# Twenty-nine narrow filler matmuls in place of six wide ones in a fused attention and feed-forward kernel

## The chip, the cores and the metric

The kernel runs on one core of a Trainium2 chip. The metric is the device time of one execution in microseconds (us). The float32 inputs lie in the chip's memory. TensorE (PE) does matmuls, VectorE (DVE), ScalarE (ACT) and GpSimd (POOL) do the elementwise work, and SyncE (SP) issues most DMAs.

## The reference

There are 8 sequences of 256 tokens with 128 features, 16 heads of 64, and a feed-forward part with 512 hidden units and ternary weights. Both parts read the same plain layer norm `xn`; attention norms it once more with weight and bias.

```python
def quantize(W):
    gamma = mean(abs(W))
    return clip(round(W / (gamma + 1e-5)), -1, 1)

xn = layernorm(x)                      # no weight or bias
xh = layernorm(xn) * ln_w + ln_b
q, k, v = (einsum('bsd,hde->bshe', xh, W) + b for W, b in ...)
scores = where(causal, einsum('bqhe,bkhe->bhqk', q, k) / 8, -inf)
z = einsum('bhqk,bkhe->bqhe', softmax(scores), v)
attn = einsum('bqhe,hed->bqd', z, W_o) + b_o
ffn = relu(xn @ quantize(W1).T + b1) @ quantize(W2).T + b2
out = x + attn + ffn
```

## The kernel before

One sequence is one batch step, and the steps of neighbouring batches interleave. Heads are worked on in 8 pairs. For a pair, `pr` projects q and k of both heads into one bank of `m_ps`, ScalarE moves them to `qk` with the bias, `s` makes the scores in `s_ps` (two alternating buffers, so `s6` waits until the exponentials of pair 4 have left its buffer), VectorE masks them and takes the maxima (`m`, L597), ScalarE takes the exponentials (`e`, L485 and L487), GpSimd divides by the sums, VectorE turns 32x32 blocks, and DMAs regroup the turned blocks into `pT` for the matmuls of `z`.

The order of the work on every engine is written out by hand, as strings of step names: `PE_HEAD` for batches 0 and 1 and the start of batch 2, `PE_PLAN` for the middle and `PE_TAIL` for the last. In `pr0+:2` the plus is the next batch and 2 is the bank of `m_ps`. `before_it` walks the PE list and notes for every step which step used its bank last; `wait_taken` makes TensorE wait until that one's result has been fetched. An engine works strictly through its own list and waits on semaphores for the others.

The head of the kernel: VectorE sets `ones` (L551) and, when the first tokens have landed, takes the statistics. GpSimd makes the scales, VectorE writes `xh_cur`, and TensorE turns it in the step `xb` (L933). VectorE makes `x2T` from that (L663), and `pr0` and `pr1` project it (L777). The step `xn` (L945) turns `xn_cur`, which GpSimd writes at L388. Then come the first scores `s0` and `s1`.

Fillers are matmuls of `ones` with `ones` whose result nobody reads. `stay_busy(n, into)` issues n of them (L727). TensorE starts with `BUSY[0]` of them as soon as `ones` is set, and issues `BUSY[1]` behind `xb`. A step kind `wk` exists that issues fillers at any place of a list; no list of this version uses it. `output_bias` (step `bo`, L889) makes 8 matmuls with 64 moving columns.

Of the kernel before, what the change touches and what calls it, by code (L numbers as in the profile page):

```python
# [10 lines left out]
P = 128  # L11
B, S, D = 8, 256, 128
H, E = 16, 64
# [31 lines left out]

BUSY = (5, 1)
PE_HEAD = ("xb:0 pr0:0 pr1:3 xn:2 s0 s1 v0:3 pr2:1 pr3:2 v1:3 s2 v2:1 s3 pr4:3 ta:0 pr5:2 pr6:1 s4 pr7:3 v3:0 "
           "xh+:1 f0:2 s5 s6 pr0+:0 bo:2 f1:1 pr1+:3 s7 xn+:0 z0:1 s0+ pr2+:3 pr3+:2 pr4+:0 s1+ pr5+:1 z1:3 s2+ "  # L50
           "z2:2 s3+ pr6+:0 oa:3 f0+:1 s4+ z3:0 s5+ v0+:1 v1+:2 pr7+:0 ob v2+:1 v3+:2 xh++:3 f1+:0 s6+ s7+ z0+:1 "
           "pr0++:0 pr1++:2 pr2++:3 xn++:0 pr3++:1 s0++")
PE_PLAN = ("z1-:2 s1 pr4:3 v0:0 pr5:2 v1:1 pr6:3 s2 s3 oa-:2 f0:3 z2-:1 z3-:0 s4 s5 pr7:1 v2:3 ob- v3:3 xh+:0 "
           "f1:2 s6 s7 z0:0 pr0+:1 pr1+:2 pr2+:3 pr3+:1 xn+:0 s0+")
PE_TAIL = ("pr4:2 s1 z1-:3 v0:0 s2 pr5:1 pr6:0 s3 z2-:2 s4 pr7:3 s5 z3-:1 oa-:0 f0:3 s6 s7 f1:1 v1:3 v2:2 v3:1 "
# [64 lines left out]
def attention_ffn_kernel(nc, x, xT, w_q, w_k, w_v, w_o, w1T_in, w2T_in, columns, outT):  # L120
# [3 lines left out]
    with ctx:  # L124
        def sb(name, shape, dt=F32):
            return ctx.enter_context(nc.sbuf_tensor(name, shape, dt))

        def sem(name):
            return ctx.enter_context(nc.semaphore(name))

        ident = sb("ident", [P, P])
        ones = sb("ones", [P, S])
        causal = sb("causal", [P, S])
        causal_first = sb("causal_first", [P, P])

# [13 lines left out]
        abs_sum = sb("abs_sum", [P, 2])  # L149
# [44 lines left out]
        s_ps = ctx.enter_context(nc.psum_tensor("s_ps", [P, 2, 2, 512], F32))  # L194
# [13 lines left out]
        abs_total = sem("abs_total")  # L208
# [71 lines left out]
        def bank(kind, index, b):  # L280
            return m_ps[:, BANK[kind, index, b], :]
# [439 lines left out]
        def _(pe):  # L721
            pe.wait_ge(ones_set, 1)

            def stay_busy(n, into):

                for _ in range(n):
                    nc.tensor.matmul(into, ones[:, 0:P], ones[:, :], start=True, stop=True)  # L727

            stay_busy(BUSY[0], s_ps[:, 1, 1, 0:S])
            pe.wait_ge(ident_set, 1)  # L730

            def wait_taken(step):

                if BEFORE[step] is None:
                    return
                kind, index, b = BEFORE[step]
                if kind == "pr":
                    wait(pe, qk_ready, PAIRS * b + index + 1)
                elif kind == "v":
                    wait(pe, v_done, 4 * b + index + 1)  # L740
                elif kind == "z":
                    wait(pe, z_lo, PAIRS // 2 * b + index + 1)
                elif kind == "tw":
                    pe.wait_ge(last_wide, index - PAIRS + 3)
                elif kind == "tn":
                    pe.wait_ge(last_narrow, 1)
                elif kind == "bo":
                    pe.wait_ge(out_bias_ready, 1)
                elif kind == "f":
                    wait(pe, f_done, 2 * b + index + 1)  # L750
                elif kind == "oa":
                    wait(pe, o_done, b + 1)
                elif kind == "xb":
                    wait(pe, x2_raw_first, 1)
                elif kind == "xh":
                    wait(pe, x2_raw, b)
                elif kind == "xn":
                    wait(pe, xn_lo, b + 1)
                elif kind == "ta":
                    pe.wait_ge(thr_ready, 1)  # L760
# [7 lines left out]
            def project(b, pair):  # L768

                if pair == 0:  # L770
                    wait_low_input(b)
                cols = slice(pair * P, pair * P + P)
                for n, kind in enumerate("qk"):
                    dst = halves("pr", pair, b)[:, n, :]
                    if b == 0:
                        wait_weights_of_pair(n, pair)
                        last = nc.tensor.matmul(dst, raw[kind][:, cols], x2T[:, :], start=True, stop=True)  # L777
                        continue
                    if b == 1 and pair % (PAIRS // 2) == 0:
                        pe.wait_ge(w_lo_done[2 * (pair // (PAIRS // 2)) + n], 1)  # L780
                    nc.tensor.matmul(dst, wlo[kind][:, cols], x2T_hi[:, :], start=True, stop=False)  # L781
                    nc.tensor.matmul(dst, whi[kind][:, cols], x2T_hi[:, :], start=False, stop=False)  # L782
                    last = nc.tensor.matmul(dst, whi[kind][:, cols], x2T_lo[:, :], start=False, stop=True)  # L783
                last.then_inc(pr_psd, 1)
# [6 lines left out]
            def values(b, n):  # L791
                half, t = divmod(n, TILES)
                if n == 0:
                    wait_low_input(b)
                toks, dst = slice(t * P, t * P + P), bank("v", n, b)
                if b == 0:
                    wait_weights(pe, 4 + half)
                    nc.tensor.matmul(dst, x2T[:, toks], raw["v"][:, HALF[half]], start=True, stop=True).then_inc(v_psd, 1)
                    return
                if b == 1:  # L800
                    pe.wait_ge(w_lo_done[4 + half], 1)
                nc.tensor.matmul(dst, x2T_lo[:, toks], whi["v"][:, HALF[half]], start=True, stop=False)
                nc.tensor.matmul(dst, x2T_hi[:, toks], wlo["v"][:, HALF[half]], start=False, stop=False)
                nc.tensor.matmul(dst, x2T_hi[:, toks], whi["v"][:, HALF[half]], start=False, stop=True).then_inc(v_psd, 1)  # L804
# [63 lines left out]
            def turn_wide(pair):  # L868
                wait_divided(pair)
                dst = halves("tw", pair, B - 1)  # L870
                for h in range(2):
                    nc.tensor.transpose(dst[:, h, 0:P], ordered(pair, h)[:, 0:P], ident[:, :])
                    last = nc.tensor.transpose(dst[:, h, P:S], ordered(pair, h)[:, P:S], ident[:, :])
                last.then_inc(last_wide_psd, 1)
# [18 lines left out]
            def hidden(b, n):  # L893
                if b == 0:
                    pe.wait_ge(tern_ready, 1)
                if n == 0:
                    wait(pe, xn_lo, b + 1)
                for half in range(2):
                    c, dst = 2 * n + half, halves("f", n, b)[:, half, :]
                    nc.tensor.matmul(dst, w1T[:, c, :], xnT_lo[:, :], start=True, stop=False)  # L900
                    last = nc.tensor.matmul(dst, w1T[:, c, :], xnT_hi[:, :], start=False, stop=True)
                last.then_inc(f_psd, 1)
# [44 lines left out]

            def total_ffn():
                pe.wait_ge(abs_ready, 1)
                nc.tensor.matmul(bank("ta", 0, 0)[:, 0:2], ones[:, 0:P], abs_sum[:, :], start=True, stop=True).then_inc(abs_total, 1)  # L950

            for kind, index, b, at in PE_STEPS:
                if at is not None:
                    wait_taken((kind, index, b))
                if kind == "pr":
                    project(b, index)
                elif kind == "v":
                    values(b, index)
                elif kind == "s":
                    scores(b, index)  # L960
                elif kind == "z":
                    heads(b, index)
                elif kind == "f":
                    hidden(b, index)
                elif kind == "oa":
                    first_output(b)
                elif kind == "ob":
                    last_output(b, slice(2, 3 if b == B - 1 else 4))
                elif kind == "oc":
                    last_output(b, slice(3, 4))  # L970
                elif kind == "tw":
                    turn_wide(index)
                elif kind == "tn":
                    turn_narrow()
                elif kind == "bo":
                    output_bias()
                elif kind == "xh":
                    turn_heads_input(b)
                elif kind == "xb":
                    turn_first_heads_input(kind)  # L980
                    stay_busy(BUSY[1], s_ps[:, 1, 1, 0:S])
                elif kind == "xn":
                    turn_hidden_input(b)
                elif kind == "wk":
                    stay_busy(index, bank(kind, index, b)[:, 0:S])
                else:
                    total_ffn()

# [36 lines left out]
```

## Time and profile before

| | |
|---|---|
| median of 3 runs | 228.21 us (227.57 to 228.99) |
| profiled execution, its own time | 227.57 us |
| its span, first to last instruction | 225.8 us |
| busy PE / DVE / ACT / POOL | 216.5 / 201.5 / 195.4 / 184.8 us |
| fillers L727 | 12 matmul records, 12 weight loads |

The profiled execution is one of the three runs. Busy time of PE is modelled from pipelined matmuls, so the starts of its records tell more than their lengths. A float32 matmul of the program is two records in the profile, each with its own weight load. The clock column gives the granted TensorE clock as a share of full speed.

### The profile page before, as it was taken

The page shows a single profiled execution, that of the slowest core. Times are in us where ns is not written, and L with a number is a line of the kernel's source. Part 1 is how long each engine was busy: PE and PEld are TensorE (multiplying, and loading weights), DVE is VectorE, ACT ScalarE, POOL GpSimd, SP SyncE. Part 2 cuts the span into 40 slices and gives each one's busy share as a digit, 9 for nine tenths or more (in the row PEclk, how much of TensorE's full clock was granted, in tenths as well). Part 3 has the DMA queues.
Part 4 walks back from the last instruction along what each step waited for, and adds up shares of the span by engine and source line. Part 5 has one row for each costly group of instructions (what it writes and reads, how often), then busy time and mean ns, then how long its engine had stood idle before and what let it go on. Part 6 is the DMA issues. An engine that isn't in the chain of part 4 may idle for free.

```text
span 225.8 us, 7611 instructions
## 1 busy us (share of the span) xinstructions
PE 216.5 (96%) x2646; PEld 182.9 (81%) x2646; DVE 201.5 (89%) x776; ACT 195.4 (87%) x733; POOL 184.8 (82%) x363
## 2 busy tenths in 40 slices
PE   7899799899999999999999998999999999999995
PEld 5667688788789888888889887988889889779874
DVE  3499979999999999989999999899999999999961
ACT  0899999987897999979998999979999799998850
POOL 5789999999967968997889978899789978987800
PEclk9999999999999999999999999999999999999999
DMA  5980576634667555735766465646756456848810
GB/s 155 300 247 3 116 167 141 140 66 126 142 139 142 119 117 137 154 104 149 165 142 142 104 131 133 144 103 142 172 127 169 73 137 134 180 105 192 207 41 23
DMA packets 24022, 30.66 MB, mean 136 GB/s; under 512 B 2608, under 2 KB 23088, under 8 KB 23984
## 3 DMA queue, kind: packets, MB, share of 16 engines
q1 hardware_dynamic: 23840, 30.16, 56.9%
q8 instruction: 21, 0.34, 0.6%
q14 instruction: 17, 0.14, 0.2%
q10 hardware_dynamic: 144, 0.02, 0.0%
HBM read 4.73 MB, written 1.05 MB: 26 GB/s over the span
## 4 chain that ended last, share of the span: by engine, by line
PE 41%; POOL 20%; ACT 15%; DVE 12%; DMA 6%; issue 2%; SPq 2%; POOLq 0%; DVEq 0%
PE s_ps L816 8%; PE m_ps L854 7%; POOL prob L309 5%; ACT prob L485 5%; DMA pT<-blocks 4%; POOL prob L308 4%; ACT prob L487 4%; DVE s_ps L597 4%; PE m_ps L781 4%; DVE blocks L610 4%; POOL xn_cur L388 3%; PE m_ps L858 3%; PE m_ps L782 3%; PE m_ps L783 3%; ACT qk L474 2%
## 5 line engine op out<-in xcount | busy, mean ns | idle before, releaser
L485 ACT ACTIVATE prob<-s_ps,neg_max 128x256 f32<-128x256 f32 x128 | 69.3, 541 | 10.5 <-DVE neg_max L597 10.3
L597 DVE CUSTOM_DVE_ANT_0 s_ps<-s_ps,causal 128x256 f32<-128x256 f32 x128 | 54.7, 427 | 8.3 <-PE s_ps L816 8.1
L309 POOL TENSOR_SCALAR prob<-prob,inv_sum 128x256 f32<-128x256 f32 x126 | 61.6, 489 | 0.0
L610 DVE STREAM_TRANSPOSE blocks<-prob 128x768 f32<-128x768 f32 x62 | 58.8, 962 | 0.8 <-POOL prob L309 0.3
L308 POOL TENSOR_SCALAR prob<-prob,inv_sum 128x128 f32<-128x128 f32 x126 | 48.1, 382 | 13.4 <-DVE inv_sum L604 13.3
L487 ACT ACTIVATE prob<-s_ps,neg_max 128x128 f32<-128x128 f32 x128 | 55.4, 433 | 0.0
L816 PE MATMUL s_ps<-qk 64*64 64x64 f32 (+2 forms) x1280 | 46.7, 278 | 0.8 <-ACT prob L487 0.7
L816 PEld LDWEIGHTS s_ps<-qk 64*64 64x64 f32 x1280 | 39.1, 132 | 9.7 <-issue 4.7
L854 PE MATMUL m_ps<-pT,v 128*64 128x256 f32 x256 | 40.0, 388 | 2.5 <-DMA pT<-blocks 2.5
L597 DVE CUSTOM_DVE_ANT_0 s_ps<-s_ps,causal_first 128x128 f32<-128x128 f32 x128 | 42.3, 331 | 0.0
L474 ACT ACTIVATE qk<-m_ps,vecs 128x256 f32<-128x256 f32 x64 | 34.9, 546 | 2.0 <-PE m_ps L783 1.6
L597 DVE DVE_READ_ACCUMULATOR2_ANT neg_max<- 128x1 f32 x256 | 36.1, 141 | 0.0
L476 ACT ACTIVATE qk<-m_ps,vecs 128x256 f32<-128x256 f32 x64 | 35.3, 553 | 0.0
L487 ACT ACTIVATION_READ_ACCUMULATOR prob<-s_ps,neg_max 128x1 f32 x128 | 34.6, 270 | 0.0
L485 ACT ACTIVATION_READ_ACCUMULATOR prob<-s_ps,neg_max 128x1 f32 x128 | 33.7, 263 | 0.0
L858 PEld LDWEIGHTS m_ps<-pT,v 128*64 128x64 f32 x256 | 19.1, 137 | 8.5
L858 PE MATMUL m_ps<-pT,v 128*64 128x128 f32 x256 | 25.2, 273 | 0.0
L616 DVE TENSOR_TENSOR zT_lo<-m_ps,zT_hi 128x512 fp32r<-128x512 f32 x32 | 21.9, 686 | 2.7 <-ACT zT_hi L497 2.4
L497 ACT ACTIVATE zT_hi<-m_ps 128x512 fp32r<-128x512 f32 x32 | 20.7, 647 | 3.6 <-PE m_ps L858 3.5
L622 DVE COPY v<-m_ps 128x512 f32<-128x512 f32 x32 | 21.6, 678 | 0.3 <-PE m_ps L804 0.3
L439 POOL TENSOR_TENSOR hT_lo<-hT,hT_hi 128x512 fp32r<-128x512 f32 x16 | 20.7, 1291 | 1.3
L854 PEld LDWEIGHTS m_ps<-pT,v 128*64 128x64 f32 x256 | 15.1, 136 | 5.4 <-issue 3.3
(122 smaller groups left out, 524.4 us busy)
## 6 DMA issues: line engine op xcount, KB each, us to landing
pT<-blocks SPq DMA_DIRECT2D x124, 192.0 KB, 3.6
xT_cur<-in_xT SPq DMA_DIRECT2D x8, 128.0 KB, 2.2
outT<-out_sb SPq DMA_DIRECT2D x8, 128.0 KB, 1.7
x_all<-in_x SPq DMA_DIRECT2D x1, 768.0 KB, 8.5
wv_raw<-in_w_v SPq DMA_DIRECT2D x2, 256.0 KB, 5.4
wo<-in_w_o SPq DMA_DIRECT2D x1, 512.0 KB, 6.5
x_all<-in_x SPq DMA_DIRECT2D x2, 128.0 KB, 3.8
wq_raw<-in_w_q SPq DMA_DIRECT2D x2, 128.0 KB, 2.7
```

Source lines behind the costliest of these rows:

```text
L308: op(first, first, inv_sum[:, j, 2 + h:3 + h], 0.0, ALU.mult, ALU.add)
L309: last = op(later, later, inv_sum[:, j, h:h + 1], 0.0, ALU.mult, ALU.add)
L474: nc.scalar.activation(qk[:, j, 0, :], halves("pr", pair, b)[:, 0, :], ACT.Identity, bias=vecs[:, BQ + pair:BQ + pair + 1])
L476: last = nc.scalar.activation(qk[:, j, 1, :].rearrange("e (g j k) -> e g j k", g=TILES, j=QT), halves("pr", pair, b)[:, 1, :].rearrange("e ...
L485: nc.scalar.activation(later, s_ps[:, pair % 2, h, 0:S].rearrange("p (g j k) -> p g j k", g=TILES, j=QT), ACT.Exp, bias=neg_max[:, j, h:h ...
L487: nc.scalar.activation(first, s_ps[:, pair % 2, h, S:W].rearrange("p (j k) -> p j k", j=QT), ACT.Exp, bias=neg_max[:, j, 2 + h:3 + h], sca ...
L597: last = nc.vector.tensor_tensor_reduce(out=sc, in0=sc, in1=mask, scale=-SCALE, scalar=-MASKED, op0=ALU.add, op1=ALU.min, accum_out=neg_ma ...
L610: nc.vector.transpose(blocks[:, duo, :, n, :, :], prob[:, pair % NBUF, :, :, :, :] .rearrange("p h j g k -> p (j g) h k")).then_inc(turned, 1)
L616: nc.vector.tensor_tensor(zT_lo[:, both, :], halves("z", duo, b), zT_hi[:, both, :].bitcast(F32), ALU.subtract).then_inc(z_lo, 1)
L816: return nc.tensor.matmul(at[side * E:side * E + E], qk[rows, j, 0, places], keys[rows], start=True, stop=True)
L854: nc.tensor.matmul(dst[h * E:h * E + E, n, :], v[:, 0, cols], turned_parts(n, h)[0], start=True, stop=False)
L858: last = nc.tensor.matmul(dst[h * E:h * E + E, n, P:S], v[:, 1, cols], turned_parts(n, h)[1], start=False, stop=True)
```

## The change

`ones` shrinks from 128x256 to 128x128. A filler has 64 moving columns and not 256. `BUSY` goes from (5, 1) to (20, 6), and a new step `wk3:0` puts three fillers into bank 0 between `s5` and `s6` of batch 0. The bank was last used by `v3`, so these fillers wait until VectorE has fetched `v3`; `pr0+`, which uses the bank next, no longer has a wait of its own for that. Nothing that the output depends on changes.

```diff
-BUSY = (5, 1)
+BUSY = (20, 6)
...
-           "xh+:1 f0:2 s5 s6 pr0+:0 bo:2 f1:1 pr1+:3 s7 xn+:0 z0:1 s0+ pr2+:3 pr3+:2 pr4+:0 s1+ pr5+:1 z1:3 s2+ "
...
+           "xh+:1 f0:2 s5 wk3:0 s6 pr0+:0 bo:2 f1:1 pr1+:3 s7 xn+:0 z0:1 s0+ pr2+:3 pr3+:2 pr4+:0 s1+ pr5+:1 "
...
-        ones = sb("ones", [P, S])
+        ones = sb("ones", [P, P])
...
             def stay_busy(n, into):
 
                 for _ in range(n):
-                    nc.tensor.matmul(into, ones[:, 0:P], ones[:, :], start=True, stop=True)
-
-            stay_busy(BUSY[0], s_ps[:, 1, 1, 0:S])
+                    nc.tensor.matmul(into, ones[:, :], ones[:, 0:E], start=True, stop=True)
+
+            stay_busy(BUSY[0], s_ps[:, 1, 1, 0:E])
             pe.wait_ge(ident_set, 1)
...
                     turn_first_heads_input(kind)
-                    stay_busy(BUSY[1], s_ps[:, 1, 1, 0:S])
+                    stay_busy(BUSY[1], s_ps[:, 1, 1, 0:E])
...
                 elif kind == "wk":
-                    stay_busy(index, bank(kind, index, b)[:, 0:S])
+                    stay_busy(index, bank(kind, index, b)[:, 0:E])
```

On TensorE, at the very start: the fillers (L727), the transposes of `xb` (L933), the fillers behind it and the first two projections (L777).

```order
 L720 UNCONDITIONAL_BRANCH
-L727 MATMUL s_ps<-ones 128x256 x5
+L727 MATMUL s_ps<-ones 128x64 x20
 L933 MATMUL m_ps<-ident,xh_cur 128x128 x2
-L727 MATMUL s_ps<-ones 128x256
+L727 MATMUL s_ps<-ones 128x64 x6
 L777 MATMUL m_ps<-x2T,wq_raw 128x256
 L777 MATMUL m_ps<-x2T,wk_raw 128x256
```

No step moved; ahead of the transposes stand 20 narrow fillers where 5 wide ones stood, and ahead of the first projection 6 where one stood.

On TensorE, in batch 0, the end of the scores `s5` and the start of `s6` (both L816).

```order
 L816 MATMUL s_ps<-qk 64x128 x2
 L816 MATMUL s_ps<-qk 64x4x16 x2
+L727 MATMUL m_ps<-ones 128x64 x3
 L816 MATMUL s_ps<-qk 64x256 x2
 L816 MATMUL s_ps<-qk 64x128 x2
```

Three fillers stand now between the two, where nothing stood. On ScalarE, GpSimd and SyncE the order is unchanged, and on VectorE only the size of the memset is another.

## Rows read from the trace of the kernel before

**Rows 1.** The page: busy us (share of the span) and instructions; granted clock in 40 slices.

```profile
PE 216.5 (96%) x2646; PEld 182.9 (81%) x2646; DVE 201.5 (89%) x776; ACT 195.4 (87%) x733; POOL 184.8 (82%) x363
PEclk9999999999999999999999999999999999999999
```

**Rows 2.** The chain that ended last, its beginning: start us, us, what.

```profile
0.72 2.44 DMA x_all<-in_x
...
6.37 2.63 POOL xn_cur L388 x2
9.05 0.44 PE m_ps L945 x2
```

**Rows 3.** Busy time (and instructions) of PE, PEld, DVE, ACT, POOL, 12 to 25 us.

```profile
12.00:25.00 13.00, 12.35 (x119) 8.50 (x117) 12.71 (x55) 12.97 (x54) 11.99 (x23) 1.00 0.33 89
```

**Rows 4.** Waits of ACT, then of PE, behind 11 us: total us, times, longest us.

```profile
ACT prob L485 <- DVE neg_max L597: 10.3, 20, 1.1
...
PE m_ps L854 <- DMA pT<-blocks: 2.5, 4, 1.0
```

**Rows 5.** Timeline (start us, us, what) of the memset and fillers; their lengths in ns.

```profile
0.85 0.27 DVE L551 MEMSET ones<- 128x256 f32 x1 [0.85 <-PEq L1014]
1.17 4.01 PE L727 MATMUL s_ps<-ones 128*128 128x256 f32 x10 [1.17 <-DVE ones L551]
1.76 1.06 PE L727 MATMUL s_ps<-ones 128*128 128x256 f32 x2
4.32 0.64 PE L727 MATMUL s_ps<-ones 128*128 128x256 f32 x2
...
L727 PEld LDWEIGHTS s_ps<-ones x12: 191/338/338, 1.2 to 5.9; 128*128 128x128 f32 x12
```

**Rows 6.** Timeline of TensorE from the step xb to the first projections.

```profile
5.58 0.49 PE L933 MATMUL m_ps<-ident,xh_cur 128*128 128x128 f32 x2 [0.40 <-DVE xh_cur L657]
5.91 0.60 PE L727 MATMUL s_ps<-ones 128*128 128x256 f32 x2
6.83 0.67 PE L777 MATMUL m_ps<-x2T,wq_raw 128*128 128x256 f32 x2 [0.33 <-DVE x2T L663]
...
7.99 0.38 PE L777 MATMUL m_ps<-x2T,wq_raw 128*128 128x256 f32 x1
8.20 0.38 PE L777 MATMUL m_ps<-x2T,wk_raw 128*128 128x256 f32 x1
```

**Rows 7.** The bias step L889: timeline, and lengths in ns (min/median/max).

```profile
27.26 1.90 PE L889 MATMUL m_ps<-vecs,wo 128*128 128x64 f32 x16
L889 PE MATMUL m_ps<-vecs,wo x16: 221/275/275, 27.3 to 28.9; 128*128 128x64 f32 x16
```

**Rows 8.** Timeline of all engines, 8 to 12 us.

```profile
8.03 0.47 ACT L474 ACTIVATE qk<-m_ps,vecs 128x256 f32<-128x256 f32 x1 [0.43 <-PE m_ps L777]
...
9.05 0.44 PE L945 MATMUL m_ps<-ident,xn_cur 128*128 128x128 f32 x2 [0.25 <-POOL xn_cur L388]
9.41 1.54 PE L816 MATMUL s_ps<-qk 64*64 64x256 f32 x40
10.50 0.43 DVE L597 CUSTOM_DVE_ANT_0 s_ps<-s_ps,causal 128x256 f32<-128x256 f32 x1 [2.09 <-PE s_ps L816]
11.27 0.47 ACT L485 ACTIVATE prob<-s_ps,neg_max 128x256 f32<-128x256 f32 x1 [0.29 <-DVE neg_max L597]
```

**Rows 9.** Timeline around s5 and s6, 23 to 27 us.

```profile
23.39 0.65 DVE L622 COPY v<-m_ps 128x512 f32<-128x512 f32 x1
23.76 0.78 PE L816 MATMUL s_ps<-qk 64*64 64x256 f32 x20
25.07 0.78 PE L816 MATMUL s_ps<-qk 64*64 64x256 f32 x20 [0.53 <-ACT prob L487]
25.64 0.73 POOL L427 TENSOR_TENSOR x2T_lo<-x2T,x2T_hi 128x256 fp32r<-128x256 f32 x1
...
26.48 0.36 PE L781 MATMUL m_ps<-x2T_hi,wq_lo 128*128 128x256 f32 x1 [0.62 <-issue]
```

More of the change, by code:

```diff
@@ L29 @@
 QT = P // QB
-BUSY = (5, 1)
+BUSY = (20, 6)
 PE_HEAD = ("xb:0 pr0:0 pr1:3 xn:2 s0 s1 v0:3 pr2:1 pr3:2 v1:3 s2 v2:1 s3 pr4:3 ta:0 pr5:2 pr6:1 s4 pr7:3 v3:0 "
-           "xh+:1 f0:2 s5 s6 pr0+:0 bo:2 f1:1 pr1+:3 s7 xn+:0 z0:1 s0+ pr2+:3 pr3+:2 pr4+:0 s1+ pr5+:1 z1:3 s2+ "
-           "z2:2 s3+ pr6+:0 oa:3 f0+:1 s4+ z3:0 s5+ v0+:1 v1+:2 pr7+:0 ob v2+:1 v3+:2 xh++:3 f1+:0 s6+ s7+ z0+:1 "
-           "pr0++:0 pr1++:2 pr2++:3 xn++:0 pr3++:1 s0++")
[3 rows of a table added]
 PE_PLAN = ("z1-:2 s1 pr4:3 v0:0 pr5:2 v1:1 pr6:3 s2 s3 oa-:2 f0:3 z2-:1 z3-:0 s4 s5 pr7:1 v2:3 ob- v3:3 xh+:0 "
@@ L949, in total_ffn @@
                 pe.wait_ge(abs_ready, 1)
-                nc.tensor.matmul(bank("ta", 0, 0)[:, 0:2], ones[:, 0:P], abs_sum[:, :], start=True, stop=True).then_inc(abs_total, 1)
+                nc.tensor.matmul(bank("ta", 0, 0)[:, 0:2], ones[:, :], abs_sum[:, :], start=True, stop=True).then_inc(abs_total, 1)
             for kind, index, b, at in PE_STEPS:
```

2 rows, old and new, of the table PE_HEAD are left out of this document.

## The prediction

> **What bounds the kernel now.** I began with the page. All four engines are busy for 82% to 96% of the span of 225.8 us [rows 1], so no single sum of work sets the end, and a change in a few filler matmuls can only matter through the time at which something else starts. The chain of waits says what comes first [rows 2]: the input load, then VectorE and GpSimd with the norm, and a transpose on TensorE at 9.05 us. Behind it stand the first scores and maxima, and at 11.27 us ScalarE's first exponential [rows 8]. From 12 to 25 us ScalarE is busy 12.97 of 13 us [rows 3]. So the head has two parts: up to 11.27 us the order of small steps counts, and behind it ScalarE takes over. What moves ScalarE's start moves what follows.
>
> Nothing later pulls the time back. The list of waits behind 11 us [rows 4] has ScalarE waiting for engines alone, VectorE above all (10.3 us in 20 waits), and TensorE for one kind of DMA, the four waits for the regrouping, which starts from VectorE's own results. No load from memory, whose time would stand still, is awaited there. A shift of the whole head is then a shift of the end.
>
> **How the fillers run now.** The profile records a float32 matmul of this program as two records, which I call halves. The 5 fillers of 256 columns are 10 halves. In [rows 5] those from 1.76 to 4.32 are 0.427 us apart (six steps in 2.56 us). The pair at 4.32 lasts 0.64 us to its end, and its second half is 0.38 long as all later ones are, so that one starts at 4.58, a step of only 0.26. The projections, also 256 columns, start 0.215 us apart (7.99, 8.20) [rows 6]. A factor of 2 is that of the two clock levels, 1.2 and 2.4 GHz; the column for the granted clock reads full speed from the start [rows 1], so here the steps tell more than it does. From 4.32 to 4.58 both levels are mixed, which puts the rise near 4.4 us. The last filler half starts at 4.80 and all are over at 5.18 (1.17 + 4.01), TensorE runs dry, and at 5.58 the first transposes (step xb) start when VectorE delivers: the fillers end 0.4 us before anybody needs TensorE. The one filler behind xb (two halves, from 5.91) is hidden too: the first projection waits for VectorE's x2T until 6.83 [rows 6].
>
> **The price of a half of 64 columns.** The change has none before, but the bias step does: 8 matmuls of 128x64 with a 128x128 stationary operand, float32, are 16 halves in 1.90 us, the last of them 0.275 long, so 15 steps in 1.62 us, 0.108 us each [rows 7]. That is half of the 0.215 us of 256 columns, not a quarter. The loads of weights are as many as the matmuls in both groups (x10 with x10, x16 with x16), so a narrow half is bound by its load of 128 columns. The Trainium skill ("TensorE: Matmul & The Clock Gate", section LDWEIGHTS) puts a load at its columns over 1.2, 107 ns for 128, and the trace agrees with 0.108 us at the high level.
>
> At the low level no row shows a half of 64 columns. From below: 0.108 us, if the load did not slow down. From above: 0.34 us, the length of one load in that stretch, if nothing overlapped [rows 5]. I take 0.216 us, twice the high level's step, since the 256-column step doubled exactly and the load's length went from 0.19 to 0.34 us with it [rows 5].
>
> **Part 1, five fillers become twenty.** The smaller memset lets TensorE start about 0.1 us earlier (the memset takes 0.27 us for 256 columns [rows 5]), at 1.07. The first step then is 0.59 less 0.21, so the second half starts at 1.45. Up to the rise at 4.4, (4.4 - 1.45) / 0.216 = 13.7 steps: 15 of the 40 halves have begun. The other 25 take 0.108 each and the last starts near 7.05. The transposes of xb, behind them in TensorE's order, start at 7.15 in place of 5.58: **+1.57 us**. Who waits for that: VectorE's x2T, then every projection, ScalarE's qk, and the first scores. VectorE had 2.09 us of idle time before the first maximum [rows 8], so it does not mind for itself.
>
> **Part 2, one filler behind xb becomes six.** 12 halves are 1.30 us. They start about 0.28 us behind the transposes (0.33 before, where the second transpose still waited for its tile) and end in a projection 1.58 us behind xb. The projection went 1.25 us behind xb (6.83 - 5.58), and would go 1.20 behind now that both tiles are ready. The cover that hid the filler (0.33 us of wait for x2T) is used up: **+0.33 us** against before. The first projection starts at 7.15 + 1.58 = 8.73, **+1.90** in all.
>
> **What gives some back.** ScalarE works from the first qk (8.03) on without a gap, through two weight splits and xnT_hi, and idles 0.29 us for VectorE's maxima only before the first exponential at 11.27 [rows 8]. It was free at 10.98; shifted by 1.90, it is free at 12.88. TensorE gives back its 0.25 us of wait for GpSimd's xn_cur before the step xn, since that is finished at 9.00 anyway (6.37 + 2.63) [rows 2, 8]: pr1 ends at 10.53, the two transposes of xn follow, and the first scores start near 10.85 (9.41 before, +1.44), the first maximum near 11.95, and its first exponential could start at 12.71. So ScalarE's own 12.88 decides: 11.27 becomes 12.88, **+1.6 us**.
>
> **Part 3, three fillers between s5 and s6.** Six halves at 0.108 are 0.65 us. The scores s5 run to 24.54 and s6 waits until 25.07 for the last exponential of its bank [rows 9]. The filler ends near 25.1 and s6 slips by 0.1 us. Behind s6 stands pr0 of the next batch, which starts at 26.48 when GpSimd has x2T_lo (25.64 + 0.73), so 0.6 us of slack covers it; The new wait for v3's eviction is over early (VectorE's copy runs 23.39 to 24.04). Cost: 0, and 0.1 us if the cover were gone. All other engines keep their order.
>
> **Sum.** +1.6 us. On the profiled execution (span 225.8, time 227.57, 1.8 us around it) that is 229.2. It was the fastest of three; their median, 228.21, lies 0.6 higher. On the median: 228.2 + 1.6 = **229.8 us**. With the load's step at 0.108 in the low stretch, 28 halves have begun at 4.4, xb starts at 5.8, and +0.6 at the projection is +0.3 at the exponential: 228.5. With 0.34, ten have begun, xb starts at 7.8, +2.3 at the exponential: 230.5.
>
> **Rivals.**
> 1. The clock rises later, for the narrower fillers. Each us that it stays low costs another 0.5 us, as the remaining halves take 0.216 in place of 0.108. With a low stretch twice as long (rise at 7.6 us) it is 1.6 + 1.6, **231.4 us**; with no rise before the last of the twenty, xb at 9.9 us and about **232.6**. It is slower by over 1% from a rise at 5.8 us on. For it: no stretch of the trace shows the level rise under such fillers, and three times before that lie 1.4 us apart may already hold different rises. Against it: the steps stay at the high level through the bias step's 16 narrow halves and all later scores [rows 7, 9].
> 2. The fillers cost what their columns cost. 20 x 64 is 5 x 256: if reloading the same ones were free, twenty last as long as five did (until 5.2 us), xb waits for VectorE as before, and six small ones behind it (0.65 us) are hidden: **228.2 us**, not slower. For it: a stationary operand that never changes. Against it: each of the ten filler halves has its own load now [rows 5]. The Trainium skill (same page, Part 2, "What happens when you issue a matmul") says that throughput is "purely `N cycles`"; by that rule it would be this case. The trace does not agree for narrow matmuls: 0.108 us for 64 columns against 0.215 for 256 [rows 6, 7].
> 3. Something unseen speeds up, as fillers between s5 and s6 that keep the clock high: over 1% (2.3 us) would need a low stretch of 4.6 us behind 24 us, and the steps of [rows 7, 9] show none.
>
> **How the numbers follow.** The forecast 0.57, the late rise 0.24, the columns 0.15, a gain 0.04. Range: 228.0 to 231.8; it takes in the bounds 228.5 and 230.5, the columns' case with 0.2 us of scatter below it, and the late rise up to somewhat more than double; left out are a rise at the very end and gains. A change of 1% (2.3 us) is about the least that a measurement of this kernel tells from none. Slower by over 1% is above 230.5: 0.24 for the late rise and 0.06 of the forecast's upper end, 0.30. Faster by over 1%: 0.03. Within 1%: 0.67.
>
> **What the profile after would show.** 40 filler halves, 0.21 to 0.22 apart at first and 0.108 behind the rise; xb near 7.15, the first projection at 8.7 with no idle time before it, xn without its wait for GpSimd, the first exponential at 12.9; six halves between s5 and s6 with s6 at most 0.15 us late against the exponentials; and from there the old pattern, 1.6 us later to the end. The forecast is wrong if the loads of the same operand run at the price of 64 columns, if the rise moves, or if a later stage takes up the shift, which would show as shorter waits on ScalarE in the second half.

## The result and the profile after

The changed kernel took 235.27 us (median of 4, 234.69 to 235.57) against 228.21 for the kernel before: **slower, ratio 1.030, 95% interval 1.026 to 1.035**. A fourth execution of the kernel before took 1163.8 us and is left out of its median and of the ratio. The forecast was 229.8 with a range to 231.8. The time lies far outside.

The timeline of TensorE in the head of the changed kernel (start us, us, what) answers to [rows 5, 6].

```profile
1.04 8.79 PE L727 MATMUL s_ps<-ones 128*128 128x64 f32 x40 [1.04 <-DVE ones L551]
9.62 0.63 PE L933 MATMUL m_ps<-ident,xh_cur 128*128 128x128 f32 x2
10.05 2.66 PE L727 MATMUL s_ps<-ones 128*128 128x64 f32 x12
12.51 1.17 PE L777 MATMUL m_ps<-x2T,wq_raw 128*128 128x256 f32 x2
13.46 1.06 PE L777 MATMUL m_ps<-x2T,wk_raw 128*128 128x256 f32 x2
14.32 1.06 PE L777 MATMUL m_ps<-x2T,wq_raw 128*128 128x256 f32 x2
15.17 1.06 PE L777 MATMUL m_ps<-x2T,wk_raw 128*128 128x256 f32 x2
16.02 0.63 PE L945 MATMUL m_ps<-ident,xn_cur 128*128 128x128 f32 x2
16.59 1.54 PE L816 MATMUL s_ps<-qk 64*64 64x256 f32 x40
```

The 40 halves take 8.58 us from their first start to that of xb, 0.214 us each, all of them at the low clock. The pairs of projections begin 0.86 us apart (13.46, 14.32, 15.17), 0.43 us a half, where they were 0.215 before. The clock rose only behind them: the transposes of xn (16.02) are still slow, 0.63 us where they were 0.44, and the first scores (16.59) run at their old speed, 1.54 us as before. In the kernel before the rise came at about 4.4 us, in this one at about 16.5.

The lines of L727 in the changed kernel (lengths in ns, first and last start) say the same of both places. The loads at the start are 333 ns long in the median, those between s5 and s6 192.

```profile
L727 PEld LDWEIGHTS s_ps<-ones x52: 287/333/337, 1.0 to 12.2; 128*128 128x128 f32 x52
L727 PE MATMUL s_ps<-ones x52: 314/421/474, 1.0 to 12.3; 128*128 128x64 f32 x52
L727 PEld LDWEIGHTS m_ps<-ones x6: 186/192/192, 31.6 to 32.2; 128*128 128x128 f32 x6
```

Who waits for it stands in the timeline of the other engines, and answers to [rows 8].

```profile
14.62 0.47 ACT L474 ACTIVATE qk<-m_ps,vecs 128x256 f32<-128x256 f32 x1 [7.44 <-PE m_ps L777]
...
17.68 0.43 DVE L597 CUSTOM_DVE_ANT_0 s_ps<-s_ps,causal 128x256 f32<-128x256 f32 x1 [5.56 <-PE s_ps L816]
...
18.45 0.47 ACT L485 ACTIVATE prob<-s_ps,neg_max 128x256 f32<-128x256 f32 x1
```

ScalarE stands idle for 7.44 us before its first projection arrives, and the first exponential starts at 18.45 and not 11.27: +7.18 us. The chain of waits now begins with the fillers themselves (start us, us, what), where GpSimd's norm stood in [rows 2].

```profile
0.82 0.18 DVE ones L551
...
1.04 8.79 PE s_ps L727 x40
9.83 0.43 PE m_ps L933 x2
10.26 2.45 PE s_ps L727 x12
12.71 3.52 PE m_ps L777 x8
16.23 0.43 PE m_ps L945 x2
```

The step xb sat behind the queue for 4.04 us (9.62 less 5.58). From xb to the first projection it is 2.89 us where it was 1.25: +1.64. From there to the first exponential it is 5.94 where it was 4.44: +1.50. The sum is the 7.18. The later order repeats the old one with that shift, for instance around the three new fillers, which answers to [rows 9].

```profile
30.93 0.78 PE L816 MATMUL s_ps<-qk 64*64 64x256 f32 x20
...
31.64 0.88 PE L727 MATMUL m_ps<-ones 128*128 128x64 f32 x6
...
32.46 0.78 PE L816 MATMUL s_ps<-qk 64*64 64x256 f32 x20
33.35 0.40 DVE L597 CUSTOM_DVE_ANT_0 s_ps<-s_ps,causal 128x256 f32<-128x256 f32 x1
33.59 0.38 PE L781 MATMUL m_ps<-x2T_hi,wq_lo 128*128 128x256 f32 x1 [0.34 <-POOL x2T_lo L427]
```

s6 went from 25.07 to 32.46 (+7.39, so 0.21 behind the shift), the maximum behind it from 26.18 to 33.35 (+7.17) and the next projection from 26.48 to 33.59 (+7.11). The slip is hidden. The maximum's line in the kernel before:

```profile
26.18 0.40 DVE L597 CUSTOM_DVE_ANT_0 s_ps<-s_ps,causal 128x256 f32<-128x256 f32 x1
```

### The profile page after: what moved, and what is told of

Same layout as the page of the kernel before. It is cut to its first block, busy times and chain, and to the rows that moved or that the text cites. A ratio compares the mean times of both kernels' runs of the same rounds, so it can differ in the third digit from the quotient of the medians.

```text
span 234.1 us, 7703 instructions
## 1 busy us (share of the span) xinstructions
PE 226.2 (97%) x2692; PEld 193.0 (82%) x2692; DVE 201.0 (86%) x776; ACT 195.4 (83%) x733; POOL 183.6 (78%) x363
## 4 chain that ended last, share of the span: by engine, by line
PE 34%; POOL 23%; DVE 15%; ACT 13%; DMA 8%; SPq 3%; issue 2%; POOLq 0%; DVEq 0%
DMA pT<-blocks 8%; POOL prob L309 7%; POOL prob L308 5%; DVE s_ps L597 5%; PE s_ps L816 5%; PE m_ps L854 5%; PE s_ps L727 5%; ACT prob L485 4%; DVE blocks L610 4%; SPq L345 3%; ACT prob L487 3%; POOL xh_cur L407 3%; POOL xn_cur L388 3%; PE m_ps L858 2%; PE m_ps L781 2%
## 5 line engine op out<-in xcount | busy, mean ns | idle before, releaser
L816 PE MATMUL s_ps<-qk 64*64 64x64 f32 (+2 forms) x1280 | 46.7, 278 | 0.4 <-ACT prob L487 0.3
L816 PEld LDWEIGHTS s_ps<-qk 64*64 64x64 f32 x1280 | 39.0, 132 | 9.4 <-issue 4.3
```

The source lines that it names most:

```text
L816: return nc.tensor.matmul(at[side * E:side * E + E], qk[rows, j, 0, places], keys[rows], start=True, stop=True)
```

## The experiments

Two questions had to be settled: whether the width of the fillers keeps the clock low or whether it rises by itself and only the queue costs, and how much each of the two is worth. Each ratio is to the kernel before, run beside the experiment; it is not the quotient of the two medians and can differ from it by 0.2%. The traces are of one execution each.

**Narrow fillers, old counts.**

```diff
-BUSY = (20, 6)
+BUSY = (5, 1)
```
(from the changed kernel, without `wk3:0`)

> The kernel before with its filler counts (5 and 1, none between s5 and s6), but 64 moving columns each. Theory A (narrow fillers do not bring the clock up): the ten halves step by 0.214 us and end near 3.4 us, the step xb starts at 5.5 us as before, the first projections still step by 0.43 us and the clock rises only behind them, so the first exponential comes about 1.8 us later than before and the time is 230.0 us. Theory B (the clock rises with time or with any filler, and the loss is the queue of fillers ahead of xb): no queue here, projections at 0.215 us, 228.2 us.

Measured: ratio 1.0062 (1.0028 to 1.0097), 229.68 against 227.77 us. TensorE's timeline:

```profile
1.04 2.39 PE L727 MATMUL s_ps<-ones 128*128 128x64 f32 x10 [1.04 <-DVE ones L551]
5.49 0.66 PE L933 MATMUL m_ps<-ident,xh_cur 128*128 128x128 f32 x2 [2.06 <-DVE xh_cur L657]
...
7.89 1.06 PE L777 MATMUL m_ps<-x2T,wk_raw 128*128 128x256 f32 x2
8.74 1.06 PE L777 MATMUL m_ps<-x2T,wq_raw 128*128 128x256 f32 x2
```

There is no queue ahead of xb (TensorE waits 2.06 us), and the projections still go at the low clock. The first exponential starts at 12.73, 1.46 us late, where theory A had 1.8; the low clock is as it said. This run alone doesn't tell narrow fillers from too short a time of them: they end near 3.4 us. The next run and the changed kernel together do, with the same number of fillers, narrow and wider.

**Twenty and six of 128 columns.**

```diff
-                    nc.tensor.matmul(into, ones[:, :], ones[:, 0:E], start=True, stop=True)
+                    nc.tensor.matmul(into, ones[:, :], ones[:, 0:P], start=True, stop=True)
```
(the outputs grow with it; from the changed kernel, without `wk3:0`)

> The counts of the changed kernel (20 and 6, none between s5 and s6), but 128 moving columns, so that at the low clock each half takes the same 0.214 us as a half of 64 columns does, bound by the load. Theory A, in the form that the share of time in which columns stream decides: the clock rises near 4.4 us, the remaining halves step by 0.108 us, xb starts near 7.2 us, 229.8 us. Theory C (what counts is the width of one matmul or the number of loads): the clock stays low through the fillers, xb at 9.6 us, 235.3 us as the changed kernel.

Measured: 1.0123 (1.0083 to 1.0163), 230.56 against 227.77 us.

```profile
1.04 6.73 PE L727 MATMUL s_ps<-ones 128*128 128x128 f32 x40 [1.04 <-DVE ones L551]
7.61 0.38 PE L933 MATMUL m_ps<-ident,xh_cur 128*128 128x128 f32 x2
7.83 1.50 PE L727 MATMUL s_ps<-ones 128*128 128x128 f32 x12
9.16 0.60 PE L777 MATMUL m_ps<-x2T,wq_raw 128*128 128x256 f32 x2
9.60 0.59 PE L777 MATMUL m_ps<-x2T,wk_raw 128*128 128x256 f32 x2
```

The same number of loads, the same 0.214 us a half at first, but the clock rises within the fillers: their steps are 0.11 us from about 5.3 us on, and the projections go at 0.215. The kernel keeps the queue and loses the low clock, and 1.2% of 3.0% to 3.5% is left. Only the columns of a filler differ from the changed kernel without its fillers between s5 and s6, which is measured below.

**The fillers between s5 and s6 alone.**

```diff
-           "xh+:1 f0:2 s5 s6 pr0+:0 ..."
+           "xh+:1 f0:2 s5 wk3:0 s6 pr0+:0 ..."
```
(from the kernel before, the three fillers 64 columns wide)

> The kernel before with the three fillers of 64 columns between s5 and s6 alone. The sum of the prediction: six halves at 0.108 us hidden behind the wait for the exponentials, 228.2 us, no difference. Rival: s6 is pushed and with it the order behind it, 228.9 us or more.

Measured: 1.0009 (0.9976 to 1.0041). No difference.

> The changed kernel without its three fillers between s5 and s6. If they cost nothing there, as in the kernel before: 235.2 us, as the changed kernel. If the order behind s6 suffers from them: 234 us or less.

This is the same edit the other way round, taken out of the changed kernel: 1.0351 (1.0309 to 1.0393), 235.9 us, against the changed kernel's 1.0304 in its own comparison. The intervals overlap, and taking them out gained nothing. No part of the loss is seen to come from them. The head of this execution repeats that of the changed kernel: xb at 9.63, the first projection at 12.51, both at the low clock.

**Five wide, then narrow ones.**

```diff
             stay_busy(BUSY[0], s_ps[:, 1, 1, 0:S])
+            for _ in range(6):
+                nc.tensor.matmul(s_ps[:, 1, 1, 0:E], ones[:, 0:P], ones[:, 0:E], start=True, stop=True)
...
-                    stay_busy(BUSY[1], s_ps[:, 1, 1, 0:S])
+                    for _ in range(6):
+                        nc.tensor.matmul(s_ps[:, 1, 1, 0:E], ones[:, 0:P], ones[:, 0:E], start=True, stop=True)
```
(from the kernel before)

> Five fillers of 256 columns as before, behind them 6 of 64, and behind xb 6 of 64. It measures the step of narrow fillers after the clock has risen and whether it stays up. If narrow ones hold it up: 12 halves at 0.108 us from 5.0 us on, xb at 6.3 us, the first projection at 7.9 us stepping by 0.215 us, the first exponential 0.8 us later, 229.0 us. If the clock falls under them: the first projections step by 0.43 us again and the time is over 230.5 us.

Measured: 1.0080 (1.0050 to 1.0111), 229.92 against 227.77 us.

```profile
1.17 4.63 PE L727 MATMUL s_ps<-ones 128*128 128x256 f32 x10 [1.17 <-DVE ones L551]
5.59 1.87 PE L731 MATMUL s_ps<-ones 128*128 128x64 f32 x12
7.30 0.39 PE L935 MATMUL m_ps<-ident,xh_cur 128*128 128x128 f32 x2
7.53 1.45 PE L984 MATMUL s_ps<-ones 128*128 128x64 f32 x12
8.81 0.65 PE L779 MATMUL m_ps<-x2T,wq_raw 128*128 128x256 f32 x2
9.30 0.59 PE L779 MATMUL m_ps<-x2T,wk_raw 128*128 128x256 f32 x2
```

In this execution the rise came not at 4.4 but later: all ten wide halves went at 0.43 us, the narrow ones first at 0.214 and from about 6.5 us on at 0.11. That put xb at 7.30 and not 6.3, and the first exponential at 12.83, 1.56 us late and not 0.8. The second group is 12 halves in 1.28 us up to the projection, 0.107 each, as priced. The clock stayed up under it. So these narrow fillers, 2.3 us of them and of xb's transposes once it had risen, did not pull the clock down, and the price of the high level was right.

**No filler at all.**

```diff
-BUSY = (5, 1)
+BUSY = (0, 0)
```
(from the kernel before)

> The kernel before without any filler. Theory A (fillers of 64 columns do nothing for the clock): this is as slow as five narrow ones, 1.4 us over the kernel before, 229.2 us, with the first projections stepping by 0.43 us. Rival (narrow ones do a part of the work): no filler at all is over 230.5 us.

Measured: 1.0093 (1.0060 to 1.0126), 229.32 against 227.52 us.

```profile
6.82 1.19 PE L777 MATMUL m_ps<-x2T,wq_raw 128*128 128x256 f32 x2 [0.76 <-DVE x2T L663]
7.80 1.06 PE L777 MATMUL m_ps<-x2T,wk_raw 128*128 128x256 f32 x2
```

The projections go at 0.43 us, and the first exponential starts at 12.87, within 0.14 us of the run with five narrow ones. No gain of five fillers of 64 columns over none is shown; the intervals overlap.

**Ten and two of 128 columns.**

```diff
-BUSY = (20, 6)
+BUSY = (10, 2)
```
(from the kernel with 128 columns, without `wk3:0`)

> Ten fillers of 128 columns, two behind xb, none between s5 and s6, on the small tile of ones. They end at about 5.3 us at the low clock, before xb is wanted. If the clock and the queue are the whole story: projections at 0.215 us, the time of the kernel before, 227.8 us. If the number of loads costs something by itself: 0.5 us or more above it.

Measured: 1.0005 (0.9971 to 1.0039), 228.16 against 227.52 us. The step xb starts at 5.44, no later than before (5.58), the projections step by 0.215 us, and no loss is seen. Twice the loads cost nothing by themselves.

**Twenty and six of 256 columns.**

```diff
-BUSY = (5, 1)
+BUSY = (20, 6)
```
(from the kernel before)

> The kernel before with 20 and 6 fillers of 256 columns. It has the queue without the low clock: with a rise near 4.4 to 7 us the 40 halves end at 11.4 to 12.7 us, 12 more at 0.215 us put the first projection at 14.3 to 15.5 us, and the first exponential comes 7 to 8.5 us late at full clock: 235 to 236.5 us. If a queue of fillers were taken up later, it would be under 233 us.

Measured: 1.0404 (1.0356 to 1.0451), 236.92 against 227.52 us, somewhat over the range that was expected.

```profile
12.47 0.38 PE L933 MATMUL m_ps<-ident,xh_cur 128*128 128x128 f32 x2
12.69 2.76 PE L727 MATMUL s_ps<-ones 128*128 128x256 f32 x12
15.28 0.59 PE L777 MATMUL m_ps<-x2T,wq_raw 128*128 128x256 f32 x2
```

The transposes and the projections go at the high clock, so this loss is the queue's, whose first twelve halves ran at the low clock. The first exponential comes at 19.24, 7.97 us late, and none of it is taken up later.

**One filler behind xb.**

```diff
-BUSY = (20, 6)
+BUSY = (20, 1)
```
(from the changed kernel, without `wk3:0`)

> The changed kernel with one filler in place of six behind xb, none between s5 and s6. It measures the second term of the prediction at the low clock: the first projection waits for VectorE's x2T at 11.1 us and not for fillers until 12.5 us, so 1.4 us less than the changed kernel, 233.8 us. If the six fillers were covered: 235.2 us.

Measured: 1.0240 (1.0194 to 1.0287), 234.06 against 228.25 us.

```profile
11.02 1.19 PE L777 MATMUL m_ps<-x2T,wq_raw 128*128 128x256 f32 x2 [0.44 <-DVE x2T L663]
...
15.13 2.17 PE L816 MATMUL s_ps<-qk 64*64 64x256 f32 x30
...
17.66 0.47 ACT L485 ACTIVATE prob<-s_ps,neg_max 128x256 f32<-128x256 f32 x1 [0.71 <-DVE neg_max L597]
```

The projection starts at 11.02 behind a wait of 0.44 us for x2T, 1.49 us before that of the changed kernel. But the first exponential starts at 17.66, only 0.79 us before the changed kernel's 18.45, where 1.4 us had been expected. The clock rose at about 17 us in this execution, so the first scores ran slowly too: 30 records take 2.17 us here, where 40 took 1.54, and ScalarE waits 0.71 us for the maxima. What the shorter queue gave, the low clock took back in part. The two runs with six in that place came to 1.030 and 1.035, so by the ratios the five fillers cost 0.6% or 1.1%, 1.5 or 2.5 us. The interval overlaps that of the changed kernel and not that of the run without its fillers between s5 and s6, so the size is uncertain.

**64 columns with a load of 64.**

```diff
-                    nc.tensor.matmul(into, ones[:, :], ones[:, 0:E], start=True, stop=True)
+                    nc.tensor.matmul(into, ones[:, 0:E], ones[:, 0:E], start=True, stop=True)
```
(output on 64 partitions; 20 and 6 of them, without `wk3:0`)

> The counts of the changed kernel with 64 moving columns, but with 64 stationary columns too, and none between s5 and s6. The load is half as long, so a half should step by 0.107 us at the low clock and the 40 halves end near 5.4 us: no queue ahead of xb. If the share of time in which columns stream brings the clock up: rise between 4.4 and 7 us, 227.8 to 228.1 us. If the width of one matmul does: no queue, but projections at 0.43 us as without fillers, 229.3 us. If the load does not get shorter: as the changed kernel, 235 us.

Measured: 1.0023 (0.9986 to 1.0061), 228.78 against 228.25 us.

```profile
1.04 4.53 PE L727 MATMUL s_ps<-ones 128*64 128x64 f32 x40 [1.04 <-DVE ones L551]
5.50 0.63 PE L933 MATMUL m_ps<-ident,xh_cur 128*128 128x128 f32 x2
6.06 0.91 PE L727 MATMUL s_ps<-ones 128*64 128x64 f32 x12
6.90 0.70 PE L777 MATMUL m_ps<-x2T,wq_raw 128*128 128x256 f32 x2
7.44 0.59 PE L777 MATMUL m_ps<-x2T,wk_raw 128*128 128x256 f32 x2
```

With half the load a half steps by 0.108 us at the low clock ((4.53 - 0.31) / 39, the last being 0.31 long), the queue is gone, and the clock is up when the projections start. It rose at about 6.1 us, as the second group began: the steps of that group are 0.06 us. The moving width is the changed kernel's. So it was not the 64 columns as such that left the clock low, but 64 columns behind a load of 128. This rests on one profiled execution; its time, 1 inside the interval, agrees.

## Why the prediction was wrong, by its own steps

**What bounds the kernel** was right. The head's shift went through to the end: the first exponential came late by 1.5 us with five narrow fillers, by 1.9 with 128 columns, by 7.2 in the changed kernel and by 8.0 with twenty wide ones, and the ratios stand at 0.6%, 1.2%, 3.0% and 4.0%, or about 1.4, 2.8, 6.9 and 9.2 us. The agreement is to about 1 us.

**The price of a narrow half** was right at both levels: 0.107 us measured where 0.108 stood, and 0.214 at the low level where the text took 0.216 between bounds of 0.108 and 0.34. The Trainium skill ("TensorE: Matmul & The Clock Gate", section LDWEIGHTS) puts a load at its columns over 1.2, 107 ns for 128. At the low level the trace does not agree: 0.214 us a half, the same for 64 and for 128 moving columns and halved with the load, and the measurement decides.

**Part 1 failed, and it is the step that made the prediction wrong.** It carried the rise at 4.4 us over from the kernel before: "Up to the rise at 4.4, (4.4 - 1.45) / 0.216 = 13.7 steps". There was no rise in the 11.5 us from the first narrow filler to the first projection. All 40 halves went at the low level and xb came at 9.62, not 7.15: +4.04 where +1.57 stood. The rise was taken as a fixed time, though it was known only under other fillers and from one execution. The run with 128 columns shows what the sum would have been worth otherwise: with a rise at 5.3 us xb starts at 7.61, the first exponential is 1.9 us late where the sum had 1.6, and the measured 1.2% is 2.8 us, with an interval from 1.9 to 3.7.

**Part 2** had the right mechanism, a cover of about 0.3 us that twelve halves use up, but it was priced at the high level: +0.33 where it measured +1.64, of which the fillers carry 1.49 (12.51 less 11.02) and the slower transposes the rest.

**What gives some back.** The two small gains came as described: xn no longer waits for GpSimd, and ScalarE takes its first exponential without a wait. But the projections also ran at the low clock, a term that the sum put at nothing: eight halves at 0.43 and not 0.215 us are 1.7 us more. From the first projection to the first exponential it is +1.50 where the sum had -0.29 (12.88 less 8.73, against 4.44).

**Part 3** was right: s6 slipped by 0.21 us behind the shift (0.1 stood), the next projection still waited for GpSimd's x2T_lo, and the fillers alone measured 1.0009.

**The first rival** was what happened, with its chance of 0.24. Its far end, no rise before the last of the twenty, put xb at 9.9 us (9.62 measured), but it priced only the first fillers, 232.6 us. Another 1.3 us for the twelve halves behind xb and 1.7 for the eight of the projections, both from its own steps, make it about 235.6 (235.27 measured). The range left this end out, and the trace of the kernel before gave no reason for that. The second rival, that narrow fillers cost what their columns cost, is refuted for a load of 128, and is what the half load brings about.

**Still open.** The profiled execution of the changed kernel is 8.3 us longer in its span and 7.2 us late at the first exponential. The medians differ by 7.1. Set against the same instructions of the kernel before, ScalarE's lag stays between 6.6 and 7.2 us up to 90 us, swings up to 8.2 behind that, and is 8.4 at 180 us: the last 1.1 us arise in the middle of the kernel and not in its head. The run with ten and two fillers of 128 columns, whose head is 0.2 us early, ends 1.6 us later in its span, so a swing of this size comes without a shift of the head as well; the kernel before spreads over 3 us from run to run by itself. What makes it was not tried. Why the clock rises at another time from one execution to the next was not tried either. Of a version that beats the kernel before no run gave a sign: those closest to it stand at 1.0005, 1.0009 and 1.0023 with 1 inside their intervals.

## What to carry to other kernels

A filler is not worth its columns: look at the step from one to the next, and if it is that of the load and not of the columns, the filler lasts longer than its columns need and, as with these of 64 columns, may leave the clock low; those of 128 columns, bound by the same load, did not. Such fillers stand in the same queue as the work, so their total at the low clock, the worst case, must end before the first real matmul is wanted. A moment at which the clock rose belongs to the work that ran before it; when that work is what changes, the moment is an unknown with a price at both ends, and everything behind it must be priced at both levels.

## What the runs showed of the hardware that was not expected

The granted clock of the profiled executions read 1.00, or 0.999 without fillers, also in those whose first 16 us went at half speed. This is the row of the changed kernel:

```profile
PEclk9999999999999999999999999999999999999999
```

Only the steps between matmuls showed the level. Read from them, the clock rose at these times, and TensorE had run this before:

| run | ahead of the rise | rise, about |
|---|---|---|
| before | 256 columns | 4.4 us |
| fillers between s5 and s6 alone | 256 columns | 6.5 to 7.1 us |
| five wide, then narrow | ten halves of 256, then 64 columns | 6.5 us |
| twenty and six of 256 | 256 columns | 6.4 us |
| twenty and six, ten and two of 128 | 128 columns | 5.3, 5.4 us |
| 64 columns with a load of 64 | 64 columns, half load | 6.1 us |
| changed, without `wk3:0`, one behind xb | 64 columns, then projections | 16.5, 15.9, 17 us |
| five and one of 64 | 64 columns, a pause, then projections | 10.6 us |
| no filler | projections alone | 11.1 us |

In none of the four executions with narrow fillers alone and a load of 128 did the clock rise before the projections, and in each of the seven others with fillers it was up by 7.1 us. The rise is not at a fixed place even for the same start: with the same five wide fillers it came near 4.4 us in one execution (a step of 0.26 us inside the fillers) and between 6.4 and 7.1 us in three others. In one of these, the kernel with only the fillers between s5 and s6 added, the step xb and the filler behind it were still slow.

```profile
5.60 0.64 PE L933 MATMUL m_ps<-ident,xh_cur 128*128 128x128 f32 x2
6.02 1.06 PE L727 MATMUL s_ps<-ones 128*128 128x256 f32 x2
7.00 0.73 PE L777 MATMUL m_ps<-x2T,wq_raw 128*128 128x256 f32 x2
7.56 0.59 PE L777 MATMUL m_ps<-x2T,wk_raw 128*128 128x256 f32 x2
```

That late rise cost nothing: its first exponential started at 11.09 us, 0.18 earlier than in [rows 8], as GpSimd had written xn_cur sooner (8.80 us, not 9.00). A low clock up to 7 us lies beside other work here; one up to 11 us, as without fillers, costs 0.9%.
